# Statistics of the second norm on GpSimd, and a new place for the turned tokens and the last tiles of q and k

### What is the reference?

```python
def _layernorm(x, axis=-1, eps=1e-05):
    m = jnp.mean(x, axis=axis, keepdims=True)
    v = jnp.var(x, axis=axis, keepdims=True)
    return (x - m) / jnp.sqrt(v + eps)
...
def reference(...):
    # x: (8, 1024, 256)
    x = x + _L0_attn_ref(_layernorm(x, axis=-1), cos, sin, wq, bq, wk, wv, bv, wo, bo)
    x = x + _L0_ffn_ref(_layernorm(x, axis=-1), gate_w, Wg, Wu, Wd, Ws_g, Ws_u, Ws_d)
    return x
# attention: q = x wq + bq, k = x wk, v = x wv + bv in 16 heads of 16; q and k of the last 256
# tokens turned by cos and sin (bf16); softmax(q k / 4) v; then times wo, plus bo
# feed-forward: softmax(x gate_w) over 16 experts, each expert takes its 128 best tokens of a
# sequence; out = sum of weight * (gelu(x Wg) * (x Wu)) Wd, plus the shared expert
```

### What does the change do?

The four gathers on VectorE are taken out of the steps. GpSimd gets the function of the first norm for the second one as well: sums of the tokens by halving adds, tokens minus average, squares, sums of squares, in eight parts in steps 24, 25, 26, 27, 30, 31, 33 and 34, and the inverse root in step 35. It writes the centred tokens straight into XN2, so that the normalising keeps only its multiplication. That moves from steps 33 to 36 to steps 36 to 39, the rotary part of the next sequence from step 29 to step 40. The last two tiles of q and k go from steps 40 and 43 to 45 to steps 37 to 40, the turned tokens of the second norm from 37, 39, 41 and 42 to 41, 42, 44 and 45. The last sequence's second norm, behind the steps, stays on VectorE.

```diff
--- before.py
+++ after.py
@@ -91,9 +91,8 @@
               16: (-1, "proj", 6), 18: (-1, "proj", 7), 19: (1, "xt", 0, 0),
               20: (1, "xt", 1, 0), 21: (1, "xt", 0, 1), 23: (1, "xt", 1, 1), 24: (1, "q", 6), 25: (1, "k", 6),
               26: (1, "q", 7), 27: (1, "k", 7), 28: (1, "q", 0), 29: (1, "k", 0), 31: (1, "q", 1),
-              32: (1, "k", 1), 33: (1, "q", 2), 34: (1, "k", 2), 35: (1, "q", 3), 36: (1, "k", 3), 37: (-1, "x2t", 0, 0),
-              39: (-1, "x2t", 1, 0), 40: (1, "q", 4), 41: (-1, "x2t", 0, 1), 42: (-1, "x2t", 1, 1),
-              43: (1, "k", 4), 44: (1, "q", 5), 45: (1, "k", 5), 47: (-1, "lg", 0), 48: (-1, "lg", 1), 49: (-1, "lg", 2),
+              32: (1, "k", 1), 33: (1, "q", 2), 34: (1, "k", 2), 35: (1, "q", 3), 36: (1, "k", 3), 37: (1, "q", 4), 38: (1, "k", 4), 39: (1, "q", 5),
+              40: (1, "k", 5), 41: (-1, "x2t", 0, 0), 42: (-1, "x2t", 1, 0), 44: (-1, "x2t", 0, 1), 45: (-1, "x2t", 1, 1), 47: (-1, "lg", 0), 48: (-1, "lg", 1), 49: (-1, "lg", 2),
               50: (-1, "lg", 3),
               51: (1, "v", 0), 52: (1, "v", 1), 53: (1, "v", 2), 
               55: (1, "v", 3), 58: (1, "v", 4), 59: (1, "v", 5), 60: (1, "v", 6),
@@ -102,6 +101,7 @@
              58: (1, "v", 4), 59: (1, "v", 5), 60: (1, "v", 6), }
 
     EARLY = (0, 1, 2, 3, 6, 7, 8, 9)
+    MIDDLE = (24, 25, 26, 27, 30, 31, 33, 34)
     LATE = (51, 53, 54, 55, 57, 58, 59, 62)
 
     def beside(V):
@@ -432,16 +432,28 @@
                     to = out if out is not None and width == 1 else s[:, :, 0:width]
                     own.inc(nc.gpsimd.tensor_tensor(to, s[:, :, 0:width], s[:, :, width:2 * width], ALU.add))
 
-            def statistics(b, part):
-
+            def statistics(n, b, part):
+
+                src, to = (XA, XA) if n == 0 else (XR, XN2)
                 by_tile = sums[:].rearrange("p (t c) -> p t c", t=TT)
                 by_half = sums[:].rearrange("p (t c) -> p t c", c=H)
+
+                def centre(half):
+                    for quarter in (2 * half, 2 * half + 1):
+                        c = slice(2 * quarter, 2 * quarter + 2)
+                        own.inc(nc.gpsimd.tensor_tensor(to[:, c, :], src[:, c, :],
+                                                        average[:, c].unsqueeze(2).to_broadcast([P, 2, H]), ALU.subtract))
+
                 half = part // 2 % 2
                 i = slice(4 * half, 4 * half + 4)
                 if part == 0:
-                    pool.wait_ge(rope_done, 2 * ROPE_TILES * max(b, 1))
-                    pool.wait_ge(xa_in, 16 * (b + 1))
-                    own.inc(nc.gpsimd.tensor_tensor(by_tile, XA[:, :, 0:H // 2], XA[:, :, H // 2:H], ALU.add))
+                    if n == 0:
+                        pool.wait_ge(rope_done, 2 * ROPE_TILES * max(b, 1))
+                        pool.wait_ge(xa_in, 16 * (b + 1))
+                    else:
+                        pool.wait_ge(x1_ready, TT * (b + 1))
+                        pool.wait_ge(xn2_out, 16 * b)
+                    own.inc(nc.gpsimd.tensor_tensor(by_tile, src[:, :, 0:H // 2], src[:, :, H // 2:H], ALU.add))
                 elif part == 1:
                     fold(by_tile, H // 2, QUAD)
                 elif part == 2:
@@ -450,29 +462,20 @@
                     own.inc(nc.gpsimd.tensor_scalar(average[:], average[:], 1.0 / H, 1.0, ALU.mult, ALU.mult))
                 elif part == 3:
                     own.wait(pool)
-                    for quarter in range(2):
-                        c = slice(2 * quarter, 2 * quarter + 2)
-                        own.inc(nc.gpsimd.tensor_tensor(XA[:, c, :], XA[:, c, :], average[:, c].unsqueeze(2).to_broadcast([P, 2, H]),
-                                                        ALU.subtract))
+                    centre(0)
                 elif part == 4 or part == 6:
                     own.wait(pool)
-                    own.inc(nc.gpsimd.tensor_tensor(by_half, XA[:, i, :], XA[:, i, :], ALU.mult))
+                    own.inc(nc.gpsimd.tensor_tensor(by_half, to[:, i, :], to[:, i, :], ALU.mult))
                     if part == 4:
-                        for quarter in range(2, 4):
-                            c = slice(2 * quarter, 2 * quarter + 2)
-                            own.inc(nc.gpsimd.tensor_tensor(XA[:, c, :], XA[:, c, :],
-                                                            average[:, c].unsqueeze(2).to_broadcast([P, 2, H]), ALU.subtract))
+                        centre(1)
                 else:
                     fold(by_half, H, 1, deviation[:, i].unsqueeze(2))
 
-            def inverse_root(n, count):
+            def inverse_root(n):
 
                 y = rstd[n]
-                if n:
-                    pool.wait_ge(stats_ready[n], TT // 2 * count)
-                else:
-                    own.wait(pool)
-                own.inc(nc.gpsimd.tensor_scalar(spread[:], squares[n] if n else deviation[:], 1.0 / H, EPS, ALU.mult, ALU.add))
+                own.wait(pool)
+                own.inc(nc.gpsimd.tensor_scalar(spread[:], deviation[:], 1.0 / H, EPS, ALU.mult, ALU.add))
                 own.wait(pool)
                 own.inc(nc.gpsimd.tensor_tensor(y[:], spread[:], minus_half[:], ALU.pow))
                 own.wait(pool)
@@ -484,15 +487,11 @@
                 own.wait(pool)
                 nc.gpsimd.tensor_tensor(y[:], y[:], refine[:], ALU.mult).then_inc(rstd_ready[n], 1)
 
-            def normalise(n, b, out, src, ready, quarter):
+            def normalise(n, b, out, ready, quarter):
 
                 pool.wait_ge(rstd_ready[n], b)
                 i = slice(2 * quarter, 2 * quarter + 2)
                 shape = [P, 2, H]
-                if n:
-                    own.inc(nc.gpsimd.tensor_tensor(out[:, i, :], src[:, i, :], mean[n][:, i].to_broadcast(shape),
-                                                    ALU.subtract))
-                    own.wait(pool)
                 nc.gpsimd.tensor_tensor(out[:, i, :], out[:, i, :], rstd[n][:, i].unsqueeze(2).to_broadcast(shape),
                                         ALU.mult).then_inc(ready[quarter // 2], 1)
 
@@ -538,21 +537,23 @@
                 if more and b and S == 10:
                     clear_maxima(b + 1)
                 if b == 0 and S in EARLY:
-                    statistics(1, EARLY.index(S))
+                    statistics(0, 1, EARLY.index(S))
                 if b == 0 and S == EARLY[-1] + 1:
-                    inverse_root(0, 1)
+                    inverse_root(0)
                 if b + 2 < B and S in LATE:
-                    statistics(b + 2, LATE.index(S))
+                    statistics(0, b + 2, LATE.index(S))
                 if b + 2 < B and S == LATE[-1] + 1:
-                    inverse_root(0, b + 2)
-                if b and S == 27:
-                    inverse_root(1, b)
+                    inverse_root(0)
+                if b and S in MIDDLE:
+                    statistics(1, b - 1, MIDDLE.index(S))
+                if b and S == MIDDLE[-1] + 1:
+                    inverse_root(1)
                 if more and 13 <= S <= 16:
-                    normalise(0, b + 2, XA, XA, xn_ready, S - 13)
-                if more and S == 29:
+                    normalise(0, b + 2, XA, xn_ready, S - 13)
+                if b and 36 <= S <= 39:
+                    normalise(1, b, XN2, xn2_ready, S - 36)
+                if more and S == 40:
                     rope(b + 1)
-                if b and 33 <= S <= 36:
-                    normalise(1, b, XN2, XR, xn2_ready, S - 33)
                 if b and 47 <= S <= 50:
                     add_bias(b, S - 47)
             scale(UNITS * B - 1)
@@ -668,12 +669,6 @@
                     maximum(m + 3)
                     if m % 32 == 28:
                         join_halves(m // 32)
-                if prev and 21 <= S <= 24:
-                    if S == 21 and b > 1:
-                        for h in range(2):
-                            dve.wait_ge(xn2_ready[h], 2 * (b - 1))
-                    dve.wait_ge(x1_ready, TT * (b - 1) + 2 * (S - 20))
-                    gather_stats(1, XR, S - 21)
                 if prev and S == 52:
                     shift_logits(b - 1)
                 if prev and S == 55:
@@ -692,7 +687,7 @@
             for pair in range(TT // 2):
                 dve.wait_ge(x1_ready, TT * (B - 1) + 2 * pair + 2)
                 gather_stats(1, XR, pair)
-            dve.wait_ge(stats_ready[1], TT // 2 * B)
+            dve.wait_ge(stats_ready[1], TT // 2)
             for k in range(RSQRT_STEPS):
                 newton(1, k)
             dve.wait_ge(xn2_out, 16 * (B - 1))
```

### What did one profiled run look like?

One profiled execution on the slowest core, in us unless ns is written; L12 is line 12 of the kernel. 1 busy time (PEld: TensorE's weight loads), 2 busy tenths in 40 slices (PEclk: granted clock), 3 DMA queues, 4 the chain that ended last, 5 costly groups with the idle time before them and its releaser, 6 DMA issues. The chain is left out here.

```text
span 2327.6 us, 42123 instructions
## 1 busy us (share of the span) xinstructions
PE 2177.5 (94%) x15502; PEld 1263.6 (54%) x15502; DVE 1858.8 (80%) x3103; ACT 1560.0 (67%) x3056; POOL 1060.1 (46%) x1561
## 2 busy tenths in 40 slices
PE   4899999999999999999999988799999999999996
PEld 3233333333333333333333323688888888888886
DVE  4899999999999999999999994677655555555553
ACT  2499999999999999998998987333333343343341
POOL 4442555554564465465452231000024666666663
PEclk8699999999999999999999999899999999999998
DMA  4002013112113122122112111523234445445442
GB/s 115 5 26 35 17 42 72 35 42 71 35 45 69 35 62 68 35 63 53 35 42 53 35 44 39 172 81 108 86 95 107 112 87 116 113 86 116 113 86 32
DMA packets 204836, 156.20 MB, mean 67 GB/s; under 512 B 110080, under 2 KB 185728, under 8 KB 204672
## 3 DMA queue, kind: packets, MB, share of 16 engines
q1 hardware_dynamic: 180096, 120.47, 18.3%
q0 software_dynamic: 24576, 33.57, 8.4%
HBM read 78.50 MB, written 50.33 MB: 55 GB/s over the span
## 5 line engine op out<-in xcount | busy, mean ns | idle before, releaser
L604 DVE TENSOR_REDUCE sb_MX<-ring 128x1 f32<-128x512 f32 x2048 | 1281.1, 682 | 64.8 <-PE ring L874 40.7
L718 ACT ACTIVATE sb_PR<-rot 128x512 f32<-128x512 f32 x2048 | 1118.4, 610 | 123.2 <-PE rot L885 107.9
L874 PE MATMUL ring<-sb_KT,sb_QT 32*128 32x512 bf16 x2048 | 503.9, 391 | 76.1 <-DVE sb_MX L604 62.9
L896 PE MATMUL pv<-sb_PR,sb_VA 128*32 128x512 f32 x4096 | 547.2, 606 | 2.6 <-ACT sb_OT L770 0.6
L874 PEld LDWEIGHTS ring<-sb_KT,sb_QT 32*128 32x128 bf16 x2048 | 122.1, 91 | 673.4 <-DVE sb_MX L604 620.1
L1228 ACT ACTIVATE ff_GL<-ff_gu 128x512 f32<-128x512 f32 x192 | 114.8, 598 | 513.7 <-PE ff_gu L63 511.4
L885 PE MATMUL rot<-sb_QT,sb_KT 32*128 32x512 bf16 x2048 | 405.5, 386 | 0.9
L61 PE MATMUL ff_gu<-ff_XH,ff_WH 128*128 128x512 f32 x768 | 300.4, 391 | 9.7 <-DVE ff_XL L1281 8.8
L62 PE MATMUL ff_gu<-ff_XL,ff_WH 128*128 128x512 f32 x768 | 300.1, 391 | 0.0
L63 PE MATMUL ff_gu<-ff_XH,ff_WL 128*128 128x512 f32 x768 | 299.6, 390 | 0.0
L1289 DVE TENSOR_TENSOR ff_HF<-ff_GL,ff_gu 128x512 f32<-128x512 f32 x192 | 131.3, 685 | 197.5 <-ACT ff_GL L1228 197.3
(11 more groups left out here) (154 smaller groups left out, 3055.2 us busy)
## 6 DMA issues: line engine op xcount, KB each, us to landing
sb_XA<-x SPq DMA_DIRECT2D x8, 1024.0 KB, 5.5
sb_XR<-x SPq DMA_DIRECT2D x8, 1024.0 KB, 5.4
out<-sb_XR SPq DMA_DIRECT2D x8, 1024.0 KB, 4.5
xn<-sb_XN SPq DMA_DIRECT2D x8, 1024.0 KB, 4.5
xn2T<-sb_XT SPq DMA_DIRECT2D x8, 1024.0 KB, 4.2
ff_XG<-xn2T SPq DMA_DIRECT2D x16, 512.0 KB, 5.4
ff_X<-out SPq DMA_DIRECT2D x16, 512.0 KB, 5.0
ff_W<-WgT SPq DMA_DIRECT2D x16, 512.0 KB, 4.3
```

What stands on the lines that cost most here:

```text
L604: nc.vector.reduce_max(MX[:, unit % 2, half, j, qt % 4:qt % 4 + 1], ring[m % RING][:], AX.X).then_inc(ring_done, 1)
L718: out = nc.scalar.activation(PR[V % P_STEPS][:, j, :], R[:], ACT.Exp, scale=0.25)
L874: nc.tensor.matmul(ring[m % RING][:], QT[g][r, P * qt:P * qt + P], KT[g][r, 512 * half:512 * half + 512], start=True, stop=True, tile_posi ...
L896: out = nc.tensor.matmul(pv_bank[head(j), :], VA[b % 2][:, kt, 4 * g + j, :], PR[V % P_STEPS][:, j, :], start=(kt == 0), stop=(kt == TT - 1))
```

### What were the times without the change?

| what | value |
| --- | --- |
| time, median of 3 runs | 2329.29 us (2329.02 to 2330.69) |
| the profiled execution's own time | 2329.34 us |
| its span | 2327.6 us |
| granted TensorE clock, mean | 0.978 |
| busy in the span: PE, DVE, ACT, POOL | 94%, 80%, 67%, 46% |
| busy in 500 to 1300 us: PE, DVE, ACT, POOL | 762.55, 780.68, 729.71, 416.48 us of 800 |
| row maxima (L604) | 2048, mean 682 ns |
| gathers of the second norm (L570), 100 to 1550 us | 32 (28 of them within the steps), mean 695 ns |

### Faster or slower?

The edit hardly moved the run time (-0.24%).

The changed kernel takes 2324.73 us, the median of 10 runs (2322.29 to 2330.41), beside 2329.95 us for the kernel before on the same chip: a ratio of 0.9976 with a 95% interval of 0.9966 to 0.9986, or 5.6 us faster by the ratio (3.3 to 7.9). Run again beside the last experiment, it had 0.9971 (0.9961 to 0.9982), 6.8 us. The range and the direction held; how the 5 us came about did not.

What follows compares the result with a forecast made beforehand. VectorE's row maxima were taken to bound the attention part. 11 us gained from the gathers less 6 us for GpSimd's stall gave 5 us faster: 2324 us, between 2312 and 2336.

Steps and rivals of the forecast that it cites:

- The range and the direction: Whole kernel: between 2312 and 2336 us, and faster, with a chance of 0.50 for faster by over 0.2%.
- the forecast's first point: Attention part: VectorE's row maxima set the pace, and the change takes four gathers of 0.69 us from among them.
- What the gathers are worth: Steps 20 to 27 of seven sequences: taking the gathers out gains 1.6 us a sequence, 11 us.
- The stall on the transposed maxima: Scores needing step 36's transposed maxima, six sequences: stall of about 1.3 us each, 8 us at most, perhaps 6 us.
- The count of GpSimd's backlog: GpSimd, counted from step 24: splitting of step 36's maxima ends near 868.5 us instead of about 865.3.
- The moved q, k and turned tokens: Later steps of each sequence: moving them exchanges copies of like length, with no gain or cost counted.

Runs made afterwards that it cites:

- the last experiment: The changed kernel with additional clears on GpSimd, about 8.9 us, ahead of the first load, so all work begins later: 2330.08 us, 0.9992 of the kernel before.

### Why the prediction came out right in its sum and wrong in its terms

The main cause of the gain: VectorE's row maxima set the pace of the attention part, and four gathers of 0.7 us per sequence no longer stand among them. The lengths given here run from one joining of maxima on VectorE to the next, eight steps apart; the steady stretch is the part of the attention from step 59 of the first sequence to the last joining. With q, k and the turned tokens in their new places but the gathers kept on VectorE, the steady stretch took 1165.25 us, with the statistics on GpSimd as well 1160.79 us, against 1167.34 us before; steps 20 to 27 went from 22.98 to 22.03 us in six sequences and from 22.14 to 20.27 us in the last. That was the forecast's first point and it held. The sum, 5 us forecast and 5.6 us (3.3 to 7.9) measured, agrees by luck: two terms were too large in opposite directions, and two that were left out, one for and one against the change, cancel.

- **What the gathers are worth** was put at 1.6 us a sequence, 11 us in all. This term was mis-sized: it measured 0.95 us in six sequences and 1.87 us in the last, 7.6 us. The forecast had seen that GpSimd's split of the last turned tile ends just before the first projection of q needs it, but took off 0.5 us for it. It costs 1.28 us: with that tile one step earlier, and nothing else changed, steps 20 to 27 took 20.75 us and the kernel 2315.4 us. The profile before had the number: in the first sequence, which has no gathers, its steps 20 to 27 (joinings at 138.38 and 160.40 us) took 22.02 us, with the same wait of 1.22 us on VectorE. That, not the 20.9 us of other steps, was the length to expect without the gathers:

```profile
138.38 0.17 DVE L610 TENSOR_TENSOR sb_MX<-sb_MX 128x16 f32<-128x16 f32 x1
...
152.57 7.79 DVE L604 TENSOR_REDUCE sb_MX<-ring 128x1 f32<-128x512 f32 x12 [1.22 <-PE ring L874]
160.40 0.17 DVE L610 TENSOR_TENSOR sb_MX<-sb_MX 128x16 f32<-128x16 f32 x1
```

- **The stall on the transposed maxima** in step 40 was put at 1.3 us in six sequences, 6 to 8 us (a transpose that leaves 3.2 us later, less 1.7 us of slack, is 1.5 us by the forecast's own figures). This is the step that failed. The count of GpSimd's backlog was right: the maxima of step 36 were split 7.6 us after their joining, against 7.9 counted. But the transpose was taken to land 3.5 us after its issue, the middle between this transpose, which took 3.9 us, and a later one of 3.2 us. Those at the same place in the other five sequences had taken 2.5 us three times, 3.3 and 3.7 us, and the median of all 96 was 2.5. With the change five of the six took 2.5 us, and the scores started 2.52 us behind the issue, just in time; the sixth took 2.9 us and held TensorE for 0.45 us. Steps 36 to 43 cost 0.8 us more over the six sequences than with the new places alone, not 6 to 8. That the mechanism exists was shown by 1.89 us more work on GpSimd: steps 36 to 43 then grew by 1.99 us, with a wait of 1.96 us for the transpose in the trace, and the kernel took 2343.86 us.
- **The moved q, k and turned tokens** were called an exchange of like for like. They bring 2.1 us in the steady stretch: 2.8 us in steps 44 to 51 (20.66 instead of 21.12 us), less 0.8 us in steps 36 to 43 (21.14 instead of 21.01). Step 43, which held a tile of k, is empty now, and VectorE finds its next banks full 0.2 us sooner there; that this is the reason is argued, not shown.
- **A cost that the forecast lacked**: with the statistics on GpSimd, an add of the rotary part comes to lie across VectorE's joining of maxima in step 43, which then lasts 0.60 instead of 0.18 us, in five of the six sequences. With the inverse root moved behind the splitting of maxima, the joining met the add before, 0.3 us off, and lasted 0.25 us; steps 44 to 51 took 20.74 instead of 21.09 us, and the steady stretch 1158.16 us. Against the kernel with the new places alone this cost is 2.1 us in all, of which the moved inverse root gave 1.7 back.
- The terms as measured: 7.6 + 2.1 for the gathers and the new places, less 3.1 for what the busier GpSimd costs between the kernel with the new places alone and the changed one (0.8 us in steps 36 to 43, 2.1 us in 44 to 51, and 0.2 us in differences of hundredths that no run explains), are 6.6 us; the steady stretch fell by 6.55.
- The profiled attention part ended 9.0 us earlier and the part behind it took 4.2 us longer (921.0 instead of 916.8 us). At the end, TensorE's half clock (1.2 GHz) fell on other parts of the same work: the products for the gates took 6.85 us instead of 3.73. The 2.4 us of the 9.0 that lie ahead of the steady stretch did not repeat. One and the same kernel took anywhere within 8 us (2322.29 to 2330.41 us). Whether the change itself lengthens the end is open: in a second profile of the changed kernel it took 920.7 us again, with the half clock in other places, and with the inverse root one step later 916.7 us. The Trainium skill, TensorE: Matmul & The Clock Gate, Part 1, calls the half-rate phase at a kernel's start "run-variable"; the two profiles of the changed kernel agree, with granted clocks of 0.65 and 0.54 from 72 to 100 us.

### What carries over to other kernels?

When an engine that sets the pace is relieved in some steps, look for the same steps where that work is absent (the first or last round) and take their length as the floor; the next wait is already there. When a helper engine gets more work, price it twice: against the deadline of what it hands over, with the durations of that very transfer in every round, and against the short instructions of the pacing engine that can now meet one of its own. And compare such kernels on their steady stretch where the clock at the beginning and end moves by more than the effect.

### What did the runs show of the hardware?

VectorE's joining of maxima, whose two small operands lie in SBUF, waited for adds of GpSimd. The joining of 128x16 values takes 0.17 to 0.18 us alone, but 0.60 us when it starts just behind the start of a GpSimd add of 0.67 us, and it ends within 0.03 us of that add's end; in the last 0.1 us of an add it took 0.18 us; with the normalising of the kernel before beside it, it took 0.48 us. The row maxima, which read PSUM, kept their 682 to 683 ns in the mean while GpSimd's busy time rose by 114 us. The Trainium skill, SBUF — State Buffer, section Who interferes with whom, says that "A DVE instruction with two SBUF inputs contends with a GpSimd instruction that reads SBUF"; the joining's 0.60 and 0.48 us beside GpSimd's work, against 0.17 us alone, agree.

The DMA transposes of the maxima of step 36 (48 in the eight profiles: six sequences in each) landed in 2.4 to 2.5 us in 38 cases, and in these no packet of an instruction queue (q8 or q14 of the profile) moved between issue and landing. In the ten others one or two did, and they took 2.5 to 4.1 us. The slowest, issued at 1042.72 us in the kernel with more GpSimd work, had this one beside it:

```profile
q8 instruction: 1, 0.02, 1.4%
```

That such a packet is what delays the transpose is likely, not shown. And a wait of TensorE can cost more than itself: behind a wait of 1.96 us its granted clock fell to 0.50 in one sequence and these eight steps took 1.5 us more, while in four others it stayed at 1.00 behind the same wait.
